# The routed experts of the last layer in blocks of 256 rows and one group, and the third layer's MLP with its units on partitions

**Profile.** One profiled execution on the slowest core, in us unless ns is written; L12 is line 12 of the kernel. 1 busy time (PEld: TensorE's weight loads), 2 busy tenths in 40 slices (PEclk: granted clock), 3 DMA queues, 4 the chain that ended last, 5 costly groups with the idle time before them and its releaser, 6 DMA issues.

```text
span 816.8 us, 16520 instructions
## 1 busy us (share of the span) xinstructions
PE 658.7 (81%) x4721; PEld 427.4 (52%) x4721; DVE 587.8 (72%) x1880; ACT 406.1 (50%) x932; POOL 317.0 (39%) x335
## 2 busy tenths in 40 slices
PE   4599877869988888887799868899842999999991
PEld 3366534336554545554466335566632766766660
DVE  4888599986669677779877556567756667666773
ACT  1367533233675766765434235655411655666651
POOL 3333222100556746674300421101275477444441
PEclk9799699885899999999899569999855899999996
DMA  5032100000010111113990000000012122232214
GB/s 154 10 87 69 30 20 19 23 16 1 19 41 19 46 31 39 39 30 90 280 280 11 1 1 0 1 2 0 14 48 71 42 73 77 57 114 60 52 31 130
DMA packets 44374, 43.49 MB, mean 53 GB/s; under 512 B 7133, under 2 KB 42085, under 8 KB 44310
## 3 DMA queue, kind: packets, MB, share of 16 engines
q1 hardware_dynamic: 40470, 36.34, 16.7%
q0 software_dynamic: 3808, 6.36, 2.4%
q10 hardware_dynamic: 32, 0.00, 0.0%
HBM read 22.43 MB, written 21.74 MB: 54 GB/s over the span
## 4 chain that ended last, share of the span: by engine, by line
PE 45%; DVE 27%; issue 11%; ACT 8%; POOL 5%; DMA 2%; DVEq 1%; SPq 1%; ACTq 0%; POOLq 0%
PE pb L898 5%; PE pb L897 5%; PE pb L967 4%; PE pb L899 4%; PE pb L986 3%; PE pb L1334 3%; PE pb L1277 3%; DVE o L1945 3%; DVE xn L1443 3%; DVE o L1770 2%; PE pb L1280 2%; PE pb L977 2%; PE pb L946 2%; PE pb L1351 2%; DVE big L1984 2%
## 5 line engine op out<-in xcount | busy, mean ns | idle before, releaser
L501 POOL TENSOR_TENSOR hl<-big,hh 128x512 f16<-128x512 f32 x72 | 83.6, 1182 | 76.5 <-ACT hh L768 76.5
L802 ACT ACTIVATE big<-pb,col 128x128 f32<-128x128 f32 x284 | 81.3, 369 | 62.1 <-PE pb L899 43.3
L897 PE MATMUL pb<-W,hh 128*128 128x128 f16 (+2 forms) x352 | 79.0, 258 | 39.4 <-POOL hl L501 25.5
L439 POOL TENSOR_TENSOR rstd_x<-var_x,minus_half 128x4 f32<-128x4 f32 x32 | 32.3, 1010 | 196.2 <-DVE var_x L1440 196.2
L561 POOL DMA_INDIRECT made<-hl,big x71 | 71.3, 1005 | 82.5 <-DVE hl L2053 73.9
L898 PE MATMUL pb<-W,hl 128*128 128x128 f16 (+2 forms) x352 | 78.6, 257 | 0.0
L899 PE MATMUL pb<-W,hh 128*128 128x128 f16 (+2 forms) x352 | 78.4, 257 | 0.0
L472 POOL TENSOR_TENSOR W<-stage,W 128x384 f16<-128x384 f32 x56 | 52.4, 937 | 48.0 <-ACT stage L580 48.0
L897 PEld LDWEIGHTS pb<-W,hh 128*128 128x128 f16 x352 | 35.3, 100 | 63.3 <-POOL hl L501 23.2
L2046 DVE CAST hh<-big 128x512 f16<-128x512 f32 x71 | 31.3, 441 | 49.1 <-ACT big L802 49.0
L768 ACT ACTIVATE hh<-big 128x512 f16<-128x512 f32 x72 | 44.4, 630 | 44.8 <-DVE big L1984 44.8
(11 more groups left out here) (289 smaller groups left out, 1787.3 us busy)
## 6 DMA issues: line engine op xcount, KB each, us to landing
sent<-row SPq DMA_DIRECT2D x12, 1040.0 KB, 15.9
stage<-moe_w SPq DMA_DIRECT2D x56, 192.0 KB, 2.4
big<-sent SPq DMA_DIRECT2D x71, 65.0 KB, 1.8
kbd<-made SPq DMA_DIRECT2D x4, 768.0 KB, 5.3
made<-hl,big POOLq DMA_INDIRECT x71, 2.4
out<-X SPq DMA_DIRECT2D x4, 256.0 KB, 4.4
X<-x SPq DMA_DIRECT2D x1, 768.0 KB, 8.7
aw<-attw SPq DMA_DIRECT2D x1, 704.0 KB, 7.2
```

Source lines behind the costliest of these rows:

```text
L501: nc.gpsimd.tensor_tensor(hl[:, j, at + c, :], big[:, j, at + c, :], hh[:, j, at + c, :], ALU.subtract).then_inc(s["split"], 1)
L802: A_(h3[u % H_RING][:, c, :], pb[u % 4][:, c * P:(c + 1) * P], ACT.Gelu, scale=1.0 / WSCALE, bias=col[:, bass.ds(C_BUP + c + 4 * e, 1)]).t ...
L897: mm(dst, sh, mh, start=start, stop=False)
```

**Starting point.**

| what | us |
|---|---|
| time, median of 3 (lowest to highest) | 814.87 (814.49 to 817.47) |
| the profiled execution's own time, and its span | 818.61, 816.8 |
| busy: PE, DVE, ACT, POOL | 658.7, 587.8, 406.1, 317.0 |
| MLP: first product's start, next stage's first scores | 457.7, 533.5 |
| first indirect send | 583.5 |
| block loop: last batch placed (DVE), first transposed rows copied | 626.2, 630.9 |
| one block's fetch, issue to landing, median | 1.8 |
| one indirect write of results, issue to landing, median | 2.4 |

**Reference program.**

```python
# third layer: MLP, hidden 512; w1, w2 ternary (rounded to -1, 0, 1 and scaled)
h = layer_norm(layernorm(x), g1, b1) @ w1.T + bias1
h = layer_norm(gelu(h), g2, b2)                  # over the 512 hidden units
x = x + h @ w2.T + bias2

# fourth layer: 12 experts, top 3, hidden 512
weight, e = top_k(softmax(layernorm(x) @ Wg), 3) # weights made to sum to 1
for each row and each of its 3 experts e:
    y += weight * (gelu(xn @ Wup[e] + bup[e]) @ Wdown[e] + bdown[e])
x = x + y
```

**Patch.** The last layer's experts take one group of all four batches, with one table of 35 blocks of 256 rows. Every send must have landed before the first block is fetched, six blocks of rows and four results are held, two rows lie on each partition of a fetched block, the second product is made in two halves of 128 rows, ScalarE alone multiplies the result by the weight, and all four batches are brought back after the last write. The MLP's two input normalisations are made as one, with a changed epsilon. The first product puts the 512 units on partitions, so the second takes Gelu's output as it stands. The inner normalisation is applied to the second product's result: its scale and shift are folded into the weights and a bias, the mean is folded into the weights, and sums of the units and of their squares come from a column of ones. The rows of the fourth layer's bias are made ready later, behind one root of the last attention.

```diff
-EARLY = BATCHES // 2
-A_BLOCKS, B_BLOCKS = 36, 35
...
+WIDE = 2 * P
+BLOCKS = ROWS * K3 // WIDE + E3 - 1
+H_RING, X_RING, Y_RING, ROW_RING = 3, 4, 4, 6
...
-        blk = [flat[:, 2048 + i * WORDS:2048 + (i + 1) * WORDS] for i in range(UNROLL)]
+        h3 = [a.rearrange("p (c t) -> p c t", t=WIDE) for a in
+              (flat[:, 0:1024], flat[:, 1024:2048], kbd[3][:, 0:2, :, :].rearrange("p b h k -> p (b h k)"))]
+        blk = [flat[:, 2048 + i * 2 * WORDS:2048 + (i + 1) * 2 * WORDS].rearrange("p (o w) -> p o w", o=2)
+               for i in range(ROW_RING)]
...
+        squares = hl[:, :, :, :].rearrange("p a b s -> p (a b s)").bitcast(F32).rearrange("p (c t) -> p c t", t=SEQ)
+        parts2 = hh[:, 0, :, :].rearrange("p b s -> p (b s)").bitcast(F32).rearrange("p (c n d) -> p c n d", n=2, d=P)
+        wide2 = hh[:, 1, :, :].rearrange("p b s -> p (b s)").bitcast(F32)
+        w2 = wide2[:, 0:4 * 130].rearrange("p (c n) -> p c n", n=130)
+        b2 = wide2[:, 640:640 + P]
...
             def fetch(j):
-                u, g, at = j % UNROLL, int(j >= A_BLOCKS), j - A_BLOCKS * (j >= A_BLOCKS)
-                if at == 0:
...
+                if j == 0:
+                    sp.wait_ge(D["table"], TABLE_STEPS + 1)
+                    sp.wait_ge(D["scattered"], 16 * TILES * K3 * BATCHES)
+                if j >= ROW_RING:
+                    sp.wait_ge(put[(j - ROW_RING) % Y_RING], 32 * ((j - ROW_RING) // Y_RING + 1))
+                base = sp.value_load(which[0:1, 64 + j:65 + j], min_val=0, max_val=E3 * ROWS)
+                sp.dma_start(blk[j % ROW_RING], sent[bass.ds(base, WIDE), :].rearrange("(p o) w -> p o w", o=2))\
+                    .then_inc(got[j % ROW_RING], 16)
             for j in range(BLOCKS):
                 fetch(j)
-                if j == A_BLOCKS + UNROLL - 1:
-                    for i in range(Y_RING):
-                        sp.wait_ge(put[i], 16 * A_BLOCKS // Y_RING)
-                    for b in range(2):
-                        bring(b)
             for i in range(Y_RING):
-                sp.wait_ge(put[i], 16 * ((BLOCKS - 1 - i) // Y_RING + 1))
-            bring(2)
-            bring(3)
+                sp.wait_ge(put[i], 32 * ((BLOCKS - 1 - i) // Y_RING + 1))
+            for b in range(BATCHES):
+                sp.dma_start(back[b], made[b * SEQ * K3:(b + 1) * SEQ * K3, :]
+                             .rearrange("(t p k) d -> p t k d", p=P, k=K3)).then_inc(ret[b], 16)
...
-            def root_again(b):
-                root(M["ln2"], LN_COUNT * b, norm_x)
-            def root_hidden(b):
-                root(M["dve"], ROOTED * b, norm_h)
+            def root_hidden(b, p):
+                pair = slice(2 * p, 2 * p + 2)
+                pool.wait_ge(M["dve"], 4 * (2 * b + p) + 3)
+                nc.gpsimd.tensor_tensor(norm_h["rstd"][:, pair], norm_h["var"][:, pair], minus_half[:, pair], ALU.pow)\
+                    .then_inc(M["dve"], 1)
+            def add_bias(b):
+                if b == 0:
+                    pool.wait_ge(M["folded"], 3)
+                pool.wait_ge(M["xn"], b + 1)
+                xs = X[:, TILES * b:TILES * (b + 1), :]
+                nc.gpsimd.tensor_tensor(xs, xs, bcast(b2, 1, TILES), ALU.add).then_inc(M["biased"], 1)
...
             roots("f2", 0)
-            root_again(0)
-            pool.wait_ge(A[2]["x"], BATCHES + ROUND0[2])
...
+            roots("f2", 1)
             for b in range(BATCHES):
-                if b + 1 < BATCHES:
-                    roots("f2", b + 1)
...
+                roots(*(("f2", b + 2) if b < 2 else ("a3", b - 2)))
+                add_bias(b)
+                root_hidden(b, 0)
+                root_hidden(b, 1)
...
             roots("a3", 2)
+            pool.wait_ge(A[2]["x"], BATCHES + ROUND0[2])
+            pool.wait_ge(ld["pair"], 32)
+            nc.gpsimd.tensor_tensor(bd_row, bd_row, scale64[0:1, :].to_broadcast([1, E3 * P]), ALU.mult)
+            pool.drain()
+            nc.gpsimd.tensor_copy(bd2[0:1, :], bd_row)
+            pool.drain()
+            nc.gpsimd.tensor_tensor(bd_low, bd_row, bd2[0:1, :], ALU.subtract).then_inc(pre["const"], 1)
             root_sent(0)
             roots("a3", 3)
             root_sent(1)
-            for q, k, t in steps[:AHEAD]:
+            for q, k, t in steps:
                 send(q, k, t)
-                if q < EARLY and (k, t) == (0, 2):
+                if q < 2 and (k, t) == (0, 2):
                     root_sent(q + 2)
-            def give(i, u):
...
+            def give(j):
+                for half in range(2):
+                    pool.wait_ge(B3["y"], 2 * j + half + 1)
+                    nc.gpsimd.indirect_dma_start(
+                        made, bass.IndirectOffsetOnAxis(blk_id[j % ROW_RING][:, half, :], 0),
+                        y3[j % Y_RING][:, half, :], None,
+                        bounds_check=ROWS * K3 - 1, oob_is_err=False).then_inc(put[j % Y_RING], 16)
             for j in range(BLOCKS):
-                give(j // UNROLL, j % UNROLL)
-                if AHEAD + j < len(steps):
-                    send(*steps[AHEAD + j])
+                give(j)
...
-                def gelu(i, u, e, first=False):
-                    if not first:
-                        act.wait_ge(s["split"], UNROLL * i + u - H_RING + 1)
-                    act.wait_ge(s["up"], UNROLL * i + u + 1)
+                def gelu(j, e):
+                    if j >= H_RING:
+                        act.wait_ge(s["split"], 2 * (j - H_RING) + 2)
                     for c in range(4):
-                        A_(h3[u % H_RING][:, c, :], pb[u % 4][:, c * P:(c + 1) * P], ACT.Gelu, scale=1.0 / WSCALE,
-                           bias=col[:, bass.ds(C_BUP + c + 4 * e, 1)]).then_inc(s["act"], 1)
...
+                        if c % 2 == 0:
+                            act.wait_ge(s["up"], 2 * j + c // 2 + 1)
+                        A_(h3[j % H_RING][:, c, :], pb[2 * (j % 2) + c // 2][:, c % 2 * WIDE:c % 2 * WIDE + WIDE],
+                           ACT.Gelu, scale=1.0 / WSCALE, bias=col[:, bass.ds(C_BUP + c + 4 * e, 1)])\
+                            .then_inc(s["act"], 1)
+                def result(j):
+                    act.wait_ge(s["dn"], j + 1)
+                    if j >= Y_RING:
+                        act.wait_ge(put[j % Y_RING], 32 * (j // Y_RING))
+                    for half in range(2):
+                        A_(y3[j % Y_RING][:, half, :], pb[6 + j % 2][:, half * P:(half + 1) * P], ACT.Identity,
+                           scale=blk[j % ROW_RING][:, half, W_WEIGHT:W_WEIGHT + 1]).then_inc(s["y"], 1)
...
             def mlp():
                 s = M
-                def prep(b):
-                    act.wait_ge(s["xT_mm"], b + 1)
...
+                def gelu(b):
+                    if b == 0:
+                        act.wait_ge(s["folded"], 1)
                     for c in range(4):
-                        ins = A_(hl_f[t % 2][:, c, :], pb[4 + t % 2][:, c * P:(c + 1) * P], ACT.Identity,
-                                 scale=col[:, C_G2 + c:C_G2 + c + 1], bias=col[:, C_B2 + c:C_B2 + c + 1])
...
+                        act.wait_ge(s["up"], 4 * b + c + 1)
+                        A_(big[:, b % 2, c, :], pb[c][:, :], ACT.Gelu, bias=b1c[:, c:c + 1]).then_inc(s["gelu"], 1)
+                def square(b):
+                    act.wait_ge(s["gelu"], 4 * b + 4)
+                    if b:
+                        act.wait_ge(s["sum"], 2 * b)
+                    for c in range(4):
+                        ins = A_(squares[:, c, :], big[:, b % 2, c, :], ACT.Square)
+                    ins.then_inc(s["square"], 1)
+                gelu(0)
+                turned("f2", 1)
+                square(0)
+                for b in range(BATCHES):
+                    if b + 1 < BATCHES:
+                        gelu(b + 1)
+                        turned(*(("f2", b + 2) if b + 2 < BATCHES else ("a3", 0)))
+                        square(b + 1)
+                    else:
                         query("a3", 0)
-                    if left:
-                        for t in range(TILES):
...
-                def turn(i, u, first=False):
...
+                def turn(j):
+                    pe.wait_ge(got[j % ROW_RING], 16 * (j // ROW_RING + 1))
+                    if j >= 2:
+                        pe.wait_ge(s["xT"], j - 1)
+                    dst = pb[4 + j % 2][:, 0:WIDE].bitcast(F16)
+                    for part in range(2):
+                        for half in range(2):
+                            at = part * WIDE + half * P
+                            ins = nc.tensor.transpose(dst[:, at:at + P], blk16[j % ROW_RING][:, half, part * P:part * P + P],
+                                                      ident16[:, :])
+                    ins.then_inc(s["tr"], 1)
+                def up(j, e):
+                    pe.wait_ge(s["xT"], j + 1)
+                    if j >= 2:
+                        pe.wait_ge(s["act"], 4 * (j - 1))
```

(240 more changed lines are left out.)

340 lines of the change are left out of this document (59 added, 281 removed).

**Predicted.** The prediction took the block loop to be bound by the ring of six fetched blocks, not TensorE. MLP, wait for sends, loop and end summed as 814.9 - 17 + 22 - 16 + 5 = 809 us, range 793 to 829.

**After the run.** New time over old: 0.967, so faster.

The changed kernel took 789.92 us (median of 4, 784.47 to 794.68) where the kernel before took 815.49 us beside it: ratio 0.967, 95% interval 0.963 to 0.971. The forecast was 809 us with a range of 793 to 829, so the direction was right and the gain four times as large as forecast (25.6 us instead of 6). A ratio here is that of the fast runs, which leave out executions more than 1.5% above the fastest of the same kernel, so it need not be the ratio of the two medians.

What follows compares the result with a forecast made beforehand.

Steps and rivals of the forecast that it cites:

- The MLP gives back 17 us: MLP stage: dropping transposes, scale and shift and normalisations cuts a batch from 15 to 11 us; whole stage minus 17 us.
- The steady batch: MLP in steady state: one batch takes 15 us before, TensorE busy 12.87 us of it, and an estimated 11 us after.
- Waiting for all sends costs 22 us: Before the block loop: no fetch until all 48 sends land, first transposes at 653 us instead of 630.7, plus 22 us.
- 4.2 us a block: Block loop: 35 blocks at 4.2 us, 143 us against 161, 2 us more to drain, minus 16 us.
- The ring: Block loop: a fetch waits for the write six blocks before; strongest slower case 4.7 us a block, 831 us (slower 0.29).
- the forecast's own round of 8.4 us: Block loop: two periods hold result, two GpSimd writes, 2.08 us of landing and the fetch, some 8.4 us.
- Four batches brought back cost 5 us: Kernel's end: four batches brought back instead of two, twelve additions instead of six, plus 5 us.

**Why the prediction was wrong.**

**The cause of the measured gain.** It is the MLP. With the MLP's changes alone the kernel took 787.5 us against 816.7 (ratio 0.965), with the block changes alone 816.6 against 816.7 (ratio 1.001). One input normalisation instead of two, together with the later preparation of the bias, but with the old form of the product, took 812.35 us (ratio 0.991, 7 us); its executions lie in two bunches, near 804 and near 814 us. So 17 to 27 of the MLP's 29 us, 22 by the ratios, came with the first product's units on partitions and the inner normalisation applied to the result. The forecast had the signs of all its steps right, but two sizes were far too small: in the traces the MLP gave 10.8 us more than forecast and the block loop 13.1 us more, of which the wait for the sends took 5.4 us back.

**"The MLP gives back 17 us": mis-sized, 27.8 us in the changed kernel and 30.9 us with the MLP's changes alone.** The forecast counted four batches at 4 us, which makes 16. The steady batch was estimated well: 11 us, measured 12.0 us in the changed kernel and 10.6 us in the run with the MLP alone. What was left out is the stage's start. Before, the second product of batch 0 came 29.3 us after the first product began (457.7 to 487.0 us). In both kernels TensorE makes the first products of batch 1 ahead of it; before, these waited until 475.9 us for that batch's second input normalisation and then ran mostly at the lower clock. Changed, that time is 10.8 us (455.2 to 466.0): 18.5 us of the stage's 27.8. The rest of the stage, 46.4 us before and 37.1 after, gave the other 9.3. The stage is only four batches long, so its start was more than a third of it.

Two parts of the change share the start. With one input normalisation and the late bias, but the old form of the product, the start took 17.2 us and the rest 46.3 us in the traced execution, which was of the bunch near 804 us. So 12.1 of the 18.5 us did not need the new form there. The new form, which takes Gelu's output as it stands, gave the other 6.4 us and all that the rest of the stage lost (34.4 us with the MLP alone). What the start took in the bunch near 814 us, six executions of ten, is not shown.

**TensorE's clock was part of that start.** The granted clock fell to its lower level near 452 us in both kernels, at the end of the attention, where TensorE had gaps. Changed, it was back at the upper level from 458 us on, and the first four products took 4.9 us instead of 10.2 with their bias products. Before, it stayed at 0.50 until about 483 us, with TensorE idle for 5.9 us before it took up batch 1. The Trainium skill, "TensorE: Matmul & The Clock Gate", section "What's actually happening", says that the default state is throttled and that activity releases the throttle; the trace agrees in part: in the kernel before TensorE was busy without a gap from 457.7 to 467.9 us and the clock still stayed at 0.50. The clock also moves between executions of one program: the run with one normalisation and the late bias lay in two bunches, near 804 us at a mean clock of 0.91 and near 814 us at 0.90. No experiment changed the clock alone, so its share of the start is not shown.

**"Waiting for all sends costs 22 us": right in kind, 27.4 us.** The first block's transposes moved from 46.9 to 74.3 us behind the first send. The 24 sends of the last two batches took what was said, about 1.28 us each (596.2 to 625.5 us). They began 39.1 us after the first send, where the kernel before began them after 35.3, and landing, the table's values and the first fetch took 4.9 us from the end of the last send, where 3 were assumed. By the traces, the first 24 sends took 3.8 us longer because GpSimd waited among them for the variance of the last batch, which VectorE now works out behind the choice of experts for the batch before: in the trace the root of that variance starts at 582.90 us after a wait of 3.45 us, where in the kernel before it followed the send ahead of it without a wait. The second 12 sends spanned 19.0 us instead of 15.2, and so they did (19.0 to 19.8 us) in every traced run with one group.

**"4.2 us a block": mis-sized, 3.80 us; and the loop gave 29 us, not 16.** The ring was rightly named: with seven fetched blocks held instead of six the kernel took 768.0 us, and a block 3.19 us. Two numbers were wrong. TensorE needs 3.19 us for a block of 256 rows, as that run shows, not 3.6. And the ring does not make two periods as long as its round, the time from the result of one block to the transposes of the block six later. TensorE transposes a block three ahead of the one that it finishes, so three periods hold the round plus one block's own TensorE time. By the forecast's own round of 8.4 us this is (8.4 + 3.19) / 3 = 3.86 us. The chain of waits of the changed kernel shows one such round:

```profile
688.01 0.38 ACT hl L805
...
689.15 0.97 POOL made L549
...
690.43 4.00 DMA made<-hl,big
...
695.16 2.11 DMA big<-sent
697.32 0.40 PE pb L1231 x4
```

It took 9.3 us with a landing of 4.00 us; with the median landing of 2.2 us it is 7.5. This is why the blocks come in threes, as at 705.35, 709.92, 713.11 and 716.30 us (where their bias products start): one gap of 4.57 and two of 3.19.

**"Four batches brought back cost 5 us": right,** 4.2 us measured.

**Why the blocks gave nothing although their loop was 29 us shorter.** With six fetched blocks held, what the loop saved was spent outside it. Padding fell (71 blocks of 128 rows are 9,088 rows, 35 of 256 are 8,960, while one group of narrow blocks would need 59, or 7,552), but all rows must have been sent first. The earlier form ran blocks during the last 18 sends. The 29 us came back as 27.4 us before the first block and 4.2 us at the end, and the run with the blocks alone shows the balance as nothing. The ring hid a gain: with seven blocks held the kernel took 768.0 us, 19.5 us less than with the MLP's changes alone.

**What to carry to other kernels.**

For a stage of a few batches, price the way of the first batch from the first product to the last one, and the clock level at which it runs, beside the steady period; taking steps out of that way gained 18.5 us here beside the 9.3 us of the rest of the stage. See also what the engine works on first: here the first batch's second product stood behind the next batch's first products. A ring's period depends on how far ahead the engine asks: with six blocks held and the transposes three ahead of the block being finished, three periods held the round plus one block's own time. Write down which block TensorE works on when it asks for which, before dividing. When a stage's loop gets shorter because all its input is collected first, put the collection on the path and compare the two; here the loop gave 29.1 us and the collection and the end took 31.6.

**What the runs showed of the hardware.**

An operation of VectorE on two operands in SBUF and one of GpSimd that reads SBUF held each other up. In the kernel before, a subtraction of 128 x 4 elements took 2.02 us where its neighbours take 0.15 to 0.16, while GpSimd ran 2.74 us on one partition; in the changed kernel a root of 128 x 4 took 1.92 us instead of 1.01, while VectorE added squares. GpSimd's and VectorE's views of the kernel before, and then those of the changed kernel (start us, us, engine, line, operation):

```profile
456.77 2.74 POOL L517 TENSOR_TENSOR stage<-stage,scale 1x1536 f32<-1x1536 f32 x1 [7.30 <-DVE X L1550]
...
457.51 2.02 DVE L1433 TENSOR_TENSOR tmp_x<-stats_x 128x4 f32<-128x4 f32 x1
459.46 0.15 DVE L1434 SCALAR_TENSOR_TENSOR var_x<-stats_x 128x4 f32<-128x4 f32 x1
```

```profile
474.64 1.92 POOL L423 TENSOR_TENSOR rstd_x<-var_x,minus_half 128x4 f32<-128x4 f32 x1 [2.32 <-DVE var_x L1420]
...
474.48 1.22 DVE L2088 TENSOR_TENSOR hl<-hl 128x1024 f32<-128x1024 f32 x1
475.73 0.69 DVE L2090 TENSOR_TENSOR oT<-hl 128x512 f32<-128x512 f32 x1
476.67 1.98 DVE L1423 TENSOR_SCALAR xn<-X,mean_x,rstd_x 128x128 f32<-128x128 f32 x4 [0.25 <-POOL rstd_x L423]
```

The root ended at 476.56 us, after both additions (the last ended at 476.42), and the normalisation behind it waited for it: this is on the chain of each steady batch of the new MLP. The Trainium skill, "SBUF — State Buffer", section "Who interferes with whom", says that a DVE instruction with two SBUF inputs contends with a GpSimd instruction that reads SBUF; the trace agrees, with 0.9 us added to the root and 1.9 us to the subtraction. With the bias work moved away and nothing else changed from the kernel with one input normalisation, the same subtraction took 0.17 us instead of 2.03.

The landing of an indirect write was not one number: median 2.2 us, up to 4.0 us in the changed kernel. With six blocks held the round with the slow landing took 9.3 us, and TensorE waited for the block behind it; with seven held no wait for fetched rows is left from 645 to 745 us.
